# A new order and PSUM plan for the six-layer loop of a fused transformer kernel, with wide gate products and warming products in its first part

## The chip, the cores and the metric

The kernel runs on one core of a Trainium2 chip. The metric is the device time of one execution in microseconds; the median of three runs of the kernel before is 3013.07 (3012.09 to 3014.18). The engines are named as in the profile: PE is TensorE (PEld its weight loads), DVE is VectorE, ACT is ScalarE, POOL is GpSimd, SP is SyncE, which here only issues DMAs.

## The reference

```python
# x, ctx: (64 sequences, 64 tokens, 128)
# 1. one mLSTM-like cross attention: q = layernorm(x), k = v = ctx, 4 heads of 32
ig, fg = concat(q, k, v) @ igate + b, concat(q, k, v) @ fgate + b
D = exp(log_D - rowmax(log_D));  C = (q k^T / sqrt(32)) * D      # causal, 64 x 64
h = C / max(|sum C|, exp(-max)) @ v;  x = x + norm_per_head(h) * scale
# 2. x = x + ffn(layernorm(x)), where ffn is six layers of
y = attn(shift(x)) + y    # 16 heads of 64, l2norm(q), l2norm(k), rotary, window of 32
y = ffn(shift(y)) + y     # layernorm, 128 -> 2 x 341, a * gelu(gate), 341 -> 128
```

All is float32. `shift` moves the second half of the channels by one token.

## The kernel before, in words

The 4096 tokens are 32 tiles of 128 (two sequences each). Two tiles make a quad (the code's pair p, with a = 0 or 1 for its tiles), so a layer has NQUAD = 16 quads and six layers have 96. The residual stream lies transposed in SBUF (`xT`), 256 columns for a quad.

The first part (to about 150 us) has no loops on the chip. Eight units of 512 tokens pass through layer norm and gate products (called stage A in the prediction); a scan over time follows; then eight units pass through the mixing (stage C: `weight_rows`, `weighted_scores`, `mixed_values`, `mixed_size`, `mixed_norm` and so on, with the next layer norm as its tail). `bias_products` (L543) multiplies the layer norm's shift with w1 of all layers, `add_biases` (L1251) adds that to the biases, and `scale_w1` (L1108) scales w1 by the gain.

The second part is a software pipeline written out by hand. Each engine has a function `step(k, q, L)`: a list of calls in a fixed order, each on behalf of a quad k, k-1, ..., k-5. The first steps of a layer are unrolled (they also split the new weights into a high and a low part), the others run in a loop on the engine (`Fori`), and a loop over layers stands around both. An engine takes its calls strictly in this order; a call waits on semaphores for the data it needs. On TensorE a call also has a list of waits that say when its PSUM bank is free, which `free(pe, ...)` issues. What happens to a quad p, tile a:

- `project(p, a, u)` (L655, matmuls L669 to L671): 512 columns of q, k, q, k, v, v for u = 0 to 5, three products each. I write P(a,u).
- ScalarE `square_qk` (L1012), VectorE `rotary` (two passes, L1416 and L1419) and `sum_squares` (L1406), then nine small Newton operations (`norm_op`); POOL `rotary_sum` (L426) and `scale_qk` (L435).
- `transposes` T(a,u) (L681), ScalarE `evacuate_t` (L1031) and `evacuate_v` (L1021).
- `scores` (L692, L698), VectorE `row_max`, `row_shift`, ScalarE `exponent` (L1040), VectorE `row_sum`, `row_inverse`, POOL `normalise` (L444), `prob_transposes` (L711), ScalarE `evacuate_pt` (L1049), `values` (L729), ScalarE `evacuate_ot` (L1060), `out_product` (L742), VectorE `residual`.
- the feed-forward part: ScalarE `ffn_input`, `ffn_centre`, `ffn_square`, `ffn_var`, `ffn_ln`, `ffn_rstd`, VectorE `ffn_scale`, three `ffn_up` (L771), three `ffn_gelu` (L1106, with a table load ahead of the first), three `ffn_hidden`, `ffn_down` (L784), VectorE `ffn_residual`.

PSUM has eight banks: P[0] to P[2], T0, S0 and S1 (together S_), O0 and O1. `UNIT[a][u]` says in which bank P(a,u) lies, `TURN[a][u]` the same for the transposes, `UPB`, `WOB`, `CEB`, `DNB` for the feed-forward part and the output product. `exp_ln_tables` (L852) loads ScalarE's exp and ln tables back once a step.

## Time and profile before

| | |
|---|---|
| median of three runs | 3013.07 us |
| the profiled execution | 3015.32 us, its span 3013.5 us |
| PE busy | 2836.8 us, 94% |
| DVE busy | 2627.5 us, 87% |
| POOL busy | 2347.8 us, 78% |
| ACT busy | 2316.3 us, 77% |
| chain that ended last | PE 73%, ACT 12%, issue 9% |
| DMA | 28.27 MB, mean 9 GB/s |

Busy is the time in which an engine had an instruction in it; TensorE's records overlap, so the distance between two starts tells more than a duration. In a timeline a row is: start, duration, engine, line, operation, output and inputs, count, and in brackets the idle time before it with what ended it. Records of one kind merge into one row.

### The profile page before, as it was taken

Reading aid. Unit: us, or ns where it says so; the run is one execution under the profiler, and the core shown is the slowest. Engines: PE = TensorE matmul, PEld = TensorE weight load, DVE = VectorE, ACT = ScalarE, POOL = GpSimd, SP = SyncE. Lnnn points to the kernel's source line nnn. Section 1 sums busy time; section 2 is a strip of 40 time slices with the busy share of each in tenths; the row PEclk is TensorE's granted clock in tenths of the full one; section 3 lists DMA queues with packets and bytes.
Section 4 is the critical chain, followed back from the end, with each engine's and each line's share of the span. In section 5 each row is a group of like instructions: output and inputs, shape, how many; then the busy total and the mean of one; then the engine's idle time right before and its main releaser. Section 6 shows DMA issues by size and latency. Waiting matters only on the chain.

```text
span 3013.5 us, 107450 instructions
## 1 busy us (share of the span) xinstructions
PE 2836.8 (94%) x38748; PEld 2298.8 (76%) x38748; DVE 2627.5 (87%) x4740; ACT 2316.3 (77%) x4228; POOL 2347.8 (78%) x2199
## 2 busy tenths in 40 slices
PE   7889999999999999999999999999999999999998
PEld 6767777777777777777777777777777777777776
DVE  5589898998989898988989898898989898988985
ACT  3467878878787878778787878878787887788785
POOL 1588888887888887788887878787788888787883
PEclk9599999999999999999999999999999999999999
DMA  4000000000000000000001000000000000000001
GB/s 134 23 2 2 0 0 0 0 14 26 1 0 0 0 14 25 2 0 0 0 2 37 2 0 0 0 1 14 26 1 0 0 1 14 5 1 0 0 0 29
DMA packets 23086, 28.27 MB, mean 9 GB/s; under 512 B 6480, under 2 KB 19792, under 8 KB 22096
## 3 DMA queue, kind: packets, MB, share of 16 engines
q1 hardware_dynamic: 22864, 25.34, 2.7%
q8 instruction: 136, 2.23, 0.3%
q14 instruction: 86, 0.70, 0.1%
HBM read 23.24 MB, written 2.10 MB: 8 GB/s over the span
## 4 chain that ended last, share of the span: by engine, by line
PE 73%; ACT 12%; issue 9%; DVE 3%; POOL 2%; ACTq 1%; DMA 0%; POOLq 0%; SPq 0%; DVEq 0%
PE o L742 10%; PE s L698 6%; PE s L711 6%; PE p L669 4%; PE p L681 4%; PE o L784 4%; PE o L729 3%; ACT vt L1021 3%; PE p L670 3%; PE p L671 3%; PE o L681 3%; PE s L681 3%; PE p L771 3%; PE o L771 2%; ACT oT L1060 2%
## 5 line engine op out<-in xcount | busy, mean ns | idle before, releaser
L426 POOL TENSOR_TENSOR arena<-arena 128x512 f32<-128x512 f32 x768 | 968.1, 1281 | 27.2 <-POOL xs_lo L415 19.6
L435 POOL TENSOR_TENSOR arena<-arena,rinv 128x512 f32<-128x512 f32 x768 | 778.1, 1044 | 187.5 <-DVE rinv L1445 168.8
L444 POOL TENSOR_TENSOR es<-es,sinv 128x1024 f32<-128x1024 f32 x192 | 365.5, 1903 | 285.7 <-DVE sinv L1486 285.7
L1406 DVE TENSOR_REDUCE ss<-sq 128x8 f32<-128x512 f32 x768 | 504.1, 677 | 1.3 <-ACT sq L1012 1.3
L669 PE MATMUL p<-w_hi,xs_hi 128*128 128x512 f32 x576 | 283.0, 491 | 115.0 <-ACT vt L1021 82.7
L1416 DVE TENSOR_TENSOR arena<-p,tabs 128x512 f32<-128x512 f32 x288 | 197.1, 684 | 198.3 <-ACT sq L1012 198.2
L742 PE MATMUL o<-oT,wo_s 128*128 128x256 f32 x1536 | 347.1, 379 | 0.0
L1012 ACT ACTIVATE sq<-p 128x512 f32<-128x512 f32 x288 | 177.1, 615 | 193.6 <-PE p L671 193.0
L742 PEld LDWEIGHTS o<-oT,wo_s 128*128 128x128 f32 x1536 | 291.3, 190 | 43.2
L1040 ACT ACTIVATE es<-es 128x1024 f32<-128x1024 f32 x192 | 202.5, 1055 | 97.4 <-DVE es L1469 97.2
L1460 DVE TENSOR_REDUCE smax<-s 128x16 f32<-128x1024 f32 x192 | 235.0, 1224 | 9.1 <-PE s L698 8.9
L669 PEld LDWEIGHTS p<-w_hi,xs_hi 128*128 128x128 f32 x576 | 109.4, 190 | 173.4 <-ACT vt L1021 122.5
L1477 DVE TENSOR_REDUCE ssum<-es 128x16 f32<-128x1024 f32 x192 | 233.2, 1215 | 1.1 <-ACT es L1040 1.1
L670 PE MATMUL p<-w_lo,xs_hi 128*128 128x512 f32 x576 | 230.5, 400 | 0.0
L1469 DVE TENSOR_TENSOR es<-s,smax 128x1024 f32<-128x1024 f32 x192 | 230.1, 1199 | 0.0
L698 PEld LDWEIGHTS s<-kT,qT 64*64 64x64 f32 x12288 | 196.6, 134 | 43.5 <-issue 43.5
L671 PE MATMUL p<-w_hi,xs_lo 128*128 128x512 f32 x576 | 229.0, 398 | 0.0
L1049 ACT COPY pT<-s 128x1024 f32<-128x1024 f32 x192 | 194.4, 1012 | 40.1 <-PE s L711 40.1
L729 PE MATMUL o<-pT,vt 64*64 64x64 f32 x12288 | 223.9, 222 | 0.0
L698 PE MATMUL s<-kT,qT 64*64 64x64 f32 x12288 | 223.0, 221 | 0.0
L711 PE MATMUL s<-ident,es 128*128 128x128 f32 x1536 | 204.7, 276 | 5.4 <-POOL es L444 5.3
L1060 ACT COPY oT<-o 128x512 f32<-128x512 f32 x384 | 208.0, 603 | 0.0
(232 smaller groups left out, 7443.1 us busy)
## 6 DMA issues: line engine op xcount, KB each, us to landing
w_raw<-in_wqkv SPq DMA_DIRECT2D x6, 1536.0 KB, 7.2
wo_s<-in_wo SPq DMA_DIRECT2D x6, 512.0 KB, 3.7
out_x<-xtok SPq DMA_DIRECT2D x8, 256.0 KB, 3.0
w_raw<-in_w SPq DMA_DIRECT2D x6, 341.0 KB, 4.0
xtok<-in_x SPq DMA_DIRECT2D x3, 512.0 KB, 7.2
arena<-in_ctx SPq DMA_DIRECT2D x3, 512.0 KB, 7.1
w_s<-in_w SPq DMA_DIRECT2D x6, 192.0 KB, 2.4
oT<-in_w SPq DMA_DIRECT2D x3, 341.0 KB, 6.8
```

What stands on the lines that cost most here:

```text
L426: gps.tensor_tensor(ad[:, c, :], cr[:, c, :], ur[:, c, :], ALU.add).then_inc(add_done, 1)
L435: gps.tensor_tensor(g3(ad[:, c, :], DH), g3(ad[:, c, :], DH), bc(rinv[:, 8 * c:8 * c + 8], DH), ALU.mult).then_inc(rv_done, 1)
L444: gps.tensor_tensor(g3(es[:, a, :], S), g3(es[:, a, :], S), bc(sinv[:, a, :], S), ALU.mult).then_inc(pn_ready, 1)
L669: mm(bk[:], xh, wh, start=True, stop=False)
L670: mm(bk[:], xh, wl, start=False, stop=False)
L671: mm(bk[:], xl, wh, start=False, stop=True).then_inc(qkv_mm, 1)
L681: last = nc.tensor.transpose(bk[:, k * 128:(k + 1) * 128], ad[:, 4 * a + u, k * 128:(k + 1) * 128], ident[:])
L698: last = mm(SC[h][HALVES[x], c:c + 64], qT[HALVES[h], a, K, s * 64:s * 64 + 64], kT[HALVES[h], a, K, s * 64:s * 64 + 64], start=False, sto ...
L711: last = nc.tensor.transpose(S_[:, b * 128:(b + 1) * 128], es[:, a, b * 128:(b + 1) * 128], ident[:])
L729: last = mm(OT[s][HALVES[h], K * 64:K * 64 + 64], vt[HALVES[s], a, hd * DH:(hd + 1) * DH], pT[HALVES[s], a, c:c + 64], start=True, stop=True)
L742: last = mm(WOB[:, 0:256], wo_s[:, k, :], oT[:, k, :], start=(k == 0), stop=(k == 7))
L1406: v.tensor_reduce(ss[:, 8 * c:8 * c + 8], g3(sq[:, u, :], DH), AX_X, ALU.add).then_inc(ss_red, 1)
```

## The change

Steady loop: the calls inside `step` on TensorE, ScalarE, VectorE and POOL are put in another order, with other banks, and the waits for free banks follow. `ffn_up` and `ffn_hidden` 1 and 2 now work on quad k-4, `ffn_rstd` on k-5 (ScalarE's count). No operation of the loop is added or removed.

First part: the gate products are two products of 512 columns onto eight rows, followed by a copy (`keep_rows`) and four small transposes; `log_weights` on VectorE is replaced by two products of 512 columns in `weight_rows`, and the exponential reads PSUM; the context copy moves from ScalarE to VectorE and the normalising pass from VectorE to POOL; buffers move; `warm(n)` issues n products of 512 columns in bf16 whose result nobody reads. The bias products move from the end of this part into the second step of the second part. The scaling of w1 for the first layer moves ahead, the table load is left out in steps without a gelu, and w1 of layer 0 is loaded once.

```diff
-        UNIT = ((P[0], P[1], S0, O1, P[2], P[0]), (O0, T0, P[1], T0, P[1], S1))
-        TURN = ((T0, P[2], O0, S1), (P[1], O1, P[1], S1))
-        UPB = (O0, P[1], P[2])
-        WOB, CEB, DNB = O1, T0, O1
+        UNIT = ((T0, O0, O1, P[0], P[0], P[1]), (P[2], O0, T0, P[2], P[1], S0))
+        TURN = ((P[2], P[1], P[2], O0), (P[2], O1, O0, O1))
+        UPB = (P[0], S1, P[1])
+        WOB, CEB, DNB = O1, T0, P[2]
...
+                sp.wait_ge(vec_ready, L + 1)
                 sp.wait_ge(w1_ready, L + 1)
                 sp.dma_start(w1_raw[:], w1[bass.ds(L + 1, 1)].rearrange("o p n -> (o p) n")).then_inc(ld_w1, 16)
```

POOL's step (k is one more than the quad whose projections run):

```diff
                 stationary_lo(k - 1, 0, local(q, 1))
                 split_lo_at(q, 2, L, 3)
+                rotary_sum(k - 2, 1, 2)
+                split_lo_at(q, 2, L, 2)
                 scale_qk(k - 2, 0, 0)
...
                 scale_qk(k - 2, 1, 1)
-                scale_qk(k - 2, 1, 2)
-                stationary_lo(k - 1, 1, local(q, 1))
                 split_lo_at(q, 2, L, 5)
                 rotary_sum(k - 2, 1, 3)
+                scale_qk(k - 2, 1, 2)
                 scale_qk(k - 2, 1, 3)
+                stationary_lo(k - 1, 1, local(q, 1))
                 rotary_sum(k - 1, 0, 0)
                 rotary_sum(k - 1, 0, 1)
                 rotary_sum(k - 1, 0, 2)
+                normalise(k - 2, 0)
                 rotary_sum(k - 1, 0, 3)
                 rotary_sum(k - 1, 1, 0)
                 split_lo_at(q, 1, L, 0)
-                normalise(k - 2, 0)
+                normalise(k - 2, 1)
                 rotary_sum(k - 1, 1, 1)
                 split_lo_at(q, 1, L, 1)
-                normalise(k - 2, 1)
-                rotary_sum(k - 1, 1, 2)
-                split_lo_at(q, 1, L, 2)
```

TensorE, first part:

```diff
+            def warm(n):
+                for k in range(n):
+                    mm(OT[0], identb[:], identb[:].unsqueeze(1).broadcast_to([128, 4, 128]), start=True, stop=True)
...
-                for k in range(4):
-                    o = SC[u % 2][:, 8 * k:8 * k + 8]
-                    mm(o, xlT[u][:, k * 128:(k + 1) * 128], wg[:, 0, :], start=True, stop=False)
-                    last = mm(o, cT[u][:, k * 128:(k + 1) * 128], wg_kv[:], start=False, stop=True)
+                mm(SC[u % 2][0:8, :], wg[:, 0, :], xlT[u], start=True, stop=False)
+                mm(SC[u % 2][0:8, :], wg_kv[:], cT[u], start=False, stop=True).then_inc(gates_mm, 1)
+            def gate_transposes(u):
+                pe.wait_ge(rows_kept, u + 1)
+                for k in range(4):
+                    last = nc.tensor.transpose(OT[u % 2][:, 8 * k:8 * k + 8], graw[u % 2][0:8, k * 128:(k + 1) * 128], ident[0:8, 0:8])
+            def bias_products_at(q, L, *before):
+                if not opening(q, 1) or not isinstance(L, int) or L > 0:
+                    return
+                free(pe, before)
...
+                            last = mm(TURN[0][0][0:FCH[c], j:j + 1], w1_all[layer][:, o:o + FCH[c]], shift, start=True, stop=True)
+                pe.wait_ge(vec_ready, 1)
...
+                for h in range(2):
+                    chosen = ident[:, 64 * h + 8 * u:64 * h + 8 * u + 8].unsqueeze(2).broadcast_to([128, 8, 64])
+                    mm(TP[h][:, :], gro[:, 3, :], chosen, start=False, stop=True, skip_group_check=True)
...
+            warm(10)
...                         # warm(6), warm(4) in units 0 and 1; warm(4) twice around the scan
-            bias_products(range(0, 4))
             x1_transposes(UNITS - 2)
-            bias_products(range(4, DEPTH))
+            pe.wait_ge(x1_kept, UNITS - 1)
+            warm(12)
             x1_transposes(UNITS - 1)
```

TensorE's step, new (the old one is printed above, from L787; only the calls and the bank waits that the prediction speaks of):

```diff
+                project(k, 0, 0, ..., [(rope_done, k - 1, 8 * k - 1)])
+                ffn_up(k - 4, 1, ..., [(pt_evac, k - 2, 2 * k - 2), (h_ready, k - 5, 3 * k - 13)])
+                project(k, 0, 1, ..., [(ot_evac, k - 2, 2 * k - 2), (rope_done, k - 1, 8 * k - 2)])
+                bias_products_at(q, L, [(rope_done, k - 1, 8 * k)])
+                transposes(k - 1, 0, 0, [(rope_done, k - 1, 8 * k)])
+                project(k, 0, 2, ...)
+                transposes(k - 1, 0, 1, [(v_evac, k - 1, 4 * k - 1)])
+                project(k, 0, 3, ...)
+                transposes(k - 1, 0, 2, [(te_done, k - 1, 8 * k - 7)])
+                ffn_centre(k - 3, [(rope_done, k, 8 * k + 1), ...])
+                transposes(k - 1, 0, 3, [(rope_done, k, 8 * k + 2), (ot_evac, k - 2, 2 * k - 2)])
+                ffn_up(k - 4, 2, ..., [(te_done, k - 1, 8 * k - 6), (h_ready, k - 5, 3 * k - 12)])
+                transposes(k - 1, 1, 0, [(te_done, k - 1, 8 * k - 5)])
+                scores(k - 1, 0, [(v_evac, k - 1, 4 * k)], [(h_ready, k - 4, 3 * k - 10), (pt_evac, k - 2, 2 * k - 2)])
+                transposes(k - 1, 1, 1, [(rope_done, k, 8 * k + 3), (ot_evac, k - 2, 2 * k - 2)])
+                ffn_var(k - 3)
+                project(k, 0, 4, ...)
+                transposes(k - 1, 1, 2, [(te_done, k - 1, 8 * k - 4)])
+                project(k, 0, 5, ..., [(h_ready, k - 4, 3 * k - 9), (te_done, k - 1, 8 * k - 6)])
+                transposes(k - 1, 1, 3, [(te_done, k - 1, 8 * k - 2)])
+                project(k, 1, 0, ...)
+                project(k, 1, 1, ...)
+                scores(k - 1, 1, [(s_sub, k - 1, 2 * k - 1)])
+                out_product(k - 2, ...)
+                prob_transposes(k - 1, 0, [(s_sub, k - 1, 2 * k)])
+                project(k, 1, 2, ...)
+                ffn_down(k - 4, ...)
+                values(k - 1, 0, ...)
+                project(k, 1, 3, ..., [(ffn_done, k - 4, k - 3), (rope_done, k, 8 * k + 5)])
+                prob_transposes(k - 1, 1, [(pt_evac, k - 1, 2 * k - 1)])
+                project(k, 1, 4, ..., [(v_evac, k, 4 * k + 2)])
+                ffn_up(k - 3, 0, ...)
+                project(k, 1, 5, ..., [(pt_evac, k - 1, 2 * k)])
+                values(k - 1, 1, [(ot_evac, k - 1, 2 * k - 1)])
```

ScalarE's step, new (its k is one more than TensorE's; the splits of the weights are left out), and VectorE's (same k as TensorE's):

```diff
+  stationary_hi(k-1,0) ffn_rstd(k-5) exponent(k-3,1) evacuate_pt(k-3,0) ffn_input(k-4) square_qk(k-2,1,2)
+  evacuate_v(k-2,0,0) evacuate_v(k-2,0,1) square_qk(k-2,1,3) evacuate_pt(k-3,1) evacuate_ot(k-3,0)
+  ffn_gelu(k-5,0) evacuate_ot(k-3,1) square_qk(k-1,0,0) evacuate_v(k-2,1,0) ffn_gelu(k-5,1)
+  evacuate_v(k-2,1,1) square_qk(k-1,0,1) evacuate_t(k-2,0,0) square_qk(k-1,0,2) evacuate_t(k-2,0,1)
+  square_qk(k-1,0,3) evacuate_t(k-2,0,2) evacuate_t(k-2,0,3) ffn_square(k-4) ffn_gelu(k-5,2)
+  exp_ln_tables(k-5) evacuate_t(k-2,1,0) stationary_hi(k-1,1) ffn_ln(k-4) evacuate_t(k-2,1,1)
+  evacuate_t(k-2,1,2) exponent(k-2,0) evacuate_t(k-2,1,3) square_qk(k-1,1,0) square_qk(k-1,1,1)
...
+  add_biases_at rotary(k,0,0) sum_squares(k,0,0) rotary(k,0,1) sum_squares(k,0,1) ffn_hidden(k-4,1)
+  rotary(k,0,2) rotary(k,0,3) row_max(k-1,0) ffn_hidden(k-4,2) row_shift(k-1,0) sum_squares(k,0,2)
+  sum_squares(k,0,3) row_sum(k-1,0) rotary(k,1,0) row_inverse(k-1,0) row_max(k-1,1) ffn_scale(k-3)
+  row_shift(k-1,1) rotary(k,1,1) residual(k-2) row_sum(k-1,1) row_inverse(k-1,1) sum_squares(k,1,0)
+  ffn_residual(k-4) sum_squares(k,1,1) sum_squares(k,1,2) rotary(k,1,2) sum_squares(k,1,3)
+  newton_ops(k) rotary(k,1,3) ffn_hidden(k-3,0)
```

## Rows read from the trace of the kernel before

**Rows 1.** Output products (L742) of the whole run: durations, first and last start

```profile
L742 PE MATMUL o<-oT,wo_s x1536: 377/379/483, 211.2 to 2990.3; 128*128 128x256 f32 x192
```

**Rows 2.** Busy time by window: PE, PEld, DVE, ACT, POOL, clock, DMA

```profile
1199.83:1228.92 29.09, 28.06 (x386) 22.73 (x385) 26.20 (x48) 23.16 (x43) 23.50 (x22) 1.00 0.01 2
```

**Rows 3.** What ended TensorE's idle time before L669: us, times

```profile
  ACT vt L1021: 205.2, 182
```

**Rows 4.** Timeline of TensorE in and around one step

```profile
1209.99 3.62 PE L742 MATMUL o<-oT,wo_s 128*128 128x256 f32 x16
1213.44 1.04 PE L711 MATMUL s<-ident,es 128*128 128x128 f32 x8
...
1221.64 0.50 PE L669 MATMUL p<-w_hi,xs_hi 128*128 128x512 f32 x1
...
1223.63 0.50 PE L669 MATMUL p<-w_hi,xs_hi 128*128 128x512 f32 x1 [1.02 <-ACT vt L1021]
...
1224.43 0.60 PE L681 MATMUL t<-ident,arena 128*128 128x128 f32 x4
1224.78 0.48 PE L669 MATMUL s<-w_hi,xs_hi 128*128 128x512 f32 x1
...
1228.71 0.60 PE L681 MATMUL p<-ident,arena 128*128 128x128 f32 x4
1229.24 0.39 PE L692 MATMUL s<-band,twin 64*128 64x512 bf16 x2
```

**Rows 5.** Timeline of ScalarE ahead of the same gap

```profile
1218.22 1.01 ACT L1049 COPY pT<-s 128x1024 f32<-128x1024 f32 x1 [0.41 <-PE s L711]
1219.13 1.08 ACT L1060 COPY oT<-o 128x512 f32<-128x512 f32 x2
1220.08 0.62 ACT L1021 COPY vt<-p 128x512 f32<-128x512 f32 x1
1220.56 0.49 ACT L1106 ACTIVATE fh<-p,vecs 85x256 f32<-85x256 f32 x1
1221.07 1.28 ACT L854 ACT_TABLE_LOAD   x1
1222.36 0.30 ACT L1002 CAST xs_hi<-xT 64x128 fp32r x1
...
1222.99 0.58 ACT L1021 COPY vt<-p 128x512 f32<-128x512 f32 x1
```

**Rows 6.** Timeline of POOL in the same step

```profile
1220.69 7.05 POOL L435 TENSOR_TENSOR arena<-arena,rinv 128x512 f32<-128x512 f32 x7 [1.82 <-DVE rinv L1445]
```

**Rows 7.** Timeline of TensorE at the end of a layer

```profile
1074.27 0.50 PE L669 MATMUL p<-w_hi,xs_hi 128*128 128x512 f32 x1 [4.23 <-issue]
```

**Rows 8.** First part: two windows as in rows 2, two rows of TensorE's timeline

```profile
0.00:50.00 50.00, 38.12 (x172) 34.85 (x172) 28.87 (x62) 20.09 (x57) 9.53 (x19) 1.00 0.68 201
...
100.00:150.00 50.00, 37.70 (x614) 35.15 (x610) 23.72 (x66) 21.24 (x57) 26.43 (x25) 0.57 0.09 33
...
19.28 1.09 PE L518 MATMUL p<-ident,arena 128*128 128x128 f32 x4
...
21.57 0.57 PE L540 MATMUL s<-fh,qT 128*128 128x8 f32 x2
```

**Rows 9.** Timeline of VectorE: mixed_size of three units in a row

```profile
87.82 0.24 DVE L1340 SCALAR_TENSOR_TENSOR fh<-o,fh 128x8 f32<-128x8 f32 x2 [1.38 <-PE o L604]
...
94.98 0.23 DVE L1340 SCALAR_TENSOR_TENSOR fh<-o,fh 128x8 f32<-128x8 f32 x2
...
104.16 0.24 DVE L1340 SCALAR_TENSOR_TENSOR fh<-o,fh 128x8 f32<-128x8 f32 x2 [1.39 <-PE o L604]
```

**Rows 10.** Timeline of TensorE: last bias products, first projection

```profile
139.79 4.56 PE L550 MATMUL p<-vecs_all,oT 128*128 128x1 f32 x24
...
150.10 0.77 PE L669 MATMUL p<-w_hi,xs_hi 128*128 128x512 f32 x1 [4.80 <-POOL xs_lo L415]
```

More of the change, by code:

```diff
@@ L627, in _ @@
                     gate_products(u - 2)
+                if unit(u - 3):
+                    gate_transposes(u - 3)
+            pe.wait_ge(gates_kept, 2 * UNITS)
+            warm(4)
             pe.wait_ge(scan_step, 4)
@@ L905, in _ @@
                     keep_norm(u - 1)
+                if unit(u - 2):
+                    keep_rows(u - 2)
             act.wait_ge(scan_step, 1)
@@ L1303, in _ @@
             ts(gro[:, 5, :], gro[:, 4, :], -1.0, None, ALU.mult).then_inc(scan_step, 1)
-            def log_weights(u):
-                if not unit(u):
-                    return
-                dve.wait_ge(rows_mm, u + 1)
-                if u == 0:
-                    dve.wait_ge(a_kept, 1)
-                since(dve, mixed_mm, u - 2)
-                for k in range(2):
-                    a = heads(a_tok, u)[:, k, :]
-                    last = tt(g3(gexp[u % 3][:, k * 512:(k + 1) * 512], S), g3(TP[k][:], S), bc(a, S), ALU.add)
-                last.then_inc(g_added, 1)
             def weighted_scores(u):
@@ L1385, in _ @@
                 x1_variance(i - 2)
-                log_weights(i + 2)
                 x1_sum_of(i - 1)
@@ L1394, in _ @@
                        ALU.mult).then_inc(tabs_ready, 1)
-                    v.tensor_copy(ss[:, 0:1], ones[:, 0:1]).then_inc(small_ready, 1)
-            add_biases()
             def sum_squares(p, a, u):
@@ L1576, in step @@
                 rotary(k, 1, 3)
-                ffn_hidden(k - 3, 2)
+                ffn_hidden(k - 3, 0)
             dve.wait_ge(x1_kept, UNITS)
```

294 lines of the change are left out of this document (151 added, 143 removed).

## The prediction

> **What bounds the kernel now.** The first view is the step itself. Output products (L742) run from 211.2 to 2990.3 us, 96 groups, so 95 intervals of 29.25 on average [rows 1]; inside one layer the interval is 29.09, and the window of exactly one step shows TensorE busy 28.06 of it, VectorE 26.20, POOL 23.50, ScalarE 23.16 [rows 2]. TensorE is the engine to watch, and what it waits for is the question. The list of waits for the projections gives it: idle 205.2 us in 182 waits until ScalarE's copy of v (L1021) [rows 3]. The timeline of TensorE shows the place: P(0,0), the first projection of a step, starts at 1221.64, the second, P(0,1), only at 1223.63, 1.99 later; the next one takes 0.80 to its successor (1223.63 to 1224.43), so 1.19 us is lost there, a little more than the idle column's 1.02, because a matmul's record overlaps the next [rows 4]. Of the smaller gaps I take the largest: scores starts 0.53 after the transposes where the same four transposes pass in 0.35 to 0.36, so 0.17 [rows 4]; two more of 0.08 and 0.15 are of the same kind. TensorE's own work is therefore 29.09 - 1.19 = 27.90 a step by the one clear pause, and 29.09 - 1.59 = 27.50 by all of them. Next I read who is late: ScalarE's timeline in that gap [rows 5]. It works without a pause: pT copy 1218.22 (0.91 to the next start), oT copy 0.95, v copy 0.48, third gelu 0.51, table load 1.28, stationary cast 0.63, and then the v copy of 0.58 that frees the bank of P(0,1) at 1223.57. The pT copy itself had idled 0.41 for prob_transposes(·,1), the second attention transposes on TensorE (L711), which end at about 1218.18. So there is a ring: P(0,1) to the end of those transposes on TensorE, then 5.4 us on ScalarE, then P(0,1) again. TensorE has only some 4.5 us of its own between them (P(1,4) 0.78, ffn_up 0.68, P(1,5) 0.9, values 1.2, P(0,0) 0.8, read in the same timeline).
>
> **The steady step after the change.** No operation is added or removed in it, so TensorE keeps 27.5 to 27.9. What changes is what stands between the ring's ends. On TensorE, behind prob_transposes(k-1,1), now stand P(1,4) 0.78, ffn_up(k-3,0) 0.67, P(1,5) 0.90, values(k-1,1) 1.20, P(0,0) 0.80 and ffn_up(k-4,1) 0.67: 5.02 us until P(0,1). On ScalarE the copy of v for (1,0) is gone from that stretch. P(0,1) is in bank O0 and waits for evacuate_ot(·,1); before that, in order, come the pT copy 0.91, evacuate_ot(·,0) 1.08 in full, the table load 1.28, gelu 0 0.38, and evacuate_ot(·,1) 1.08, with about 0.2 for two handoffs, 4.94 [rows 5]. The transposes' record outlasts their slot by 0.17, so the ring needs 5.10 against 5.02: period 27.50 + 0.08 = 27.6.
>
> I then laid TensorE's 33 pieces end to end from the duration rows, P(0,0) at 0, and walked the other engines' lists beside them, a handoff costing 0.1 and TensorE's results coming 0.17 to 0.24 after their slot. What each thin place has to spare: T(0,3) behind rotary(k,0,1) 0.3; scores(0) behind the fourth evacuate_t 0.2; P(0,5) behind ffn_hidden(k-4,2) 0.2; scores(1) behind exponent(k-1,0) and the last evacuate_t 0.1; prob_transposes(0) behind row_shift(k-1,1) 0.2 and behind POOL's normalise 0.9; P(1,3) behind ffn_residual 0.4; prob_transposes(1) behind normalise(k-1,1) 0.4; P(1,5) behind the pT copy 0.1; values(1) behind evacuate_ot(k-1,0) 0.0. The eight transposes have most room: scale_qk runs seven pieces in 7.05 [rows 6], starts 0.3 us after the Newton steps and is ready 1 to 2 us ahead of each. VectorE, with 26.20 of work, closes its own round at 26.9. So no single wait holds TensorE by more than 0.1, but nine have less than 0.5 to spare, and a copy of 0.6 can take 0.7 beside other traffic. All hit costs at most some 0.8; none costs 0. I take 27.65 (bounds 27.5 and 28.5). Gain 1.44 a step; of the 95 intervals I count 93 (the last two are in the drain): 134 us.
>
> The ends of a layer keep their cost. At 1074.27 TensorE has stood 4.23 us for "issue" [rows 7], four times in the run, each where the loop over layers begins a new round; the loops are the same. POOL's split of w_lo moves (piece 2 behind piece 3, both ahead of scale_qk): 1.3 us later in one step in 16, in the shadow of that same pause. SyncE waits once more (vec_ready) ahead of the load of w1, with the load of w2 queued behind it; both are needed four steps later. 0, bounds -5 and +10.
>
> **Before the first projection** (150.10, [rows 10]). Stage A, eight units to 54.5 us. TensorE is the limit: a gate product (two records, 0.57, the next one 0.43 later) stands eight times in a unit, 3.4 us, and two groups of four transposes add 1.9, together 5.3. Four transposes last 1.09 where they last 0.60 later, so TensorE is at its lower level, 1.2 GHz, whatever the clock column of that window says (1.00) [rows 4, 8]. After the change a unit has two 512-column products. At the upper level 256 columns of the same type take 0.43 (3.45 for the eight of L742 [rows 4]), so 1.7, plus eight full transposes 0.7 and four small ones 0.2 to 0.4: 2.8 us. VectorE then decides: five passes over 128x512, each 0.60 to the next (estimated from the 0.57 to 0.69 that such passes take all over the trace), a small add, and one wait for ScalarE, 3.4 us a unit against 5.3. Eight units give 15, less 2 for the ten warming products ahead of the first: -13. At the lower level a unit would take 2 x 1.72 + 2.0 + 1.1 = 6.5 us, +10. I take -12, as the new work is dense and wide.
>
> Stage C, the eight units to 130 us. log_weights leaves VectorE (1.2 us), but where it stood VectorE waits anyway: at 104.16 it has idled 1.39 for mixed_values [rows 9]. The unit is a ring, weighted_scores, mixed_values, size, square, sum, rate, norm. From 94.98 to 104.16, with TensorE at the lower level in mixed_values, it took 9.2; from 87.82 to 94.98, with that product at the upper level, 7.2 and no wait for TensorE [rows 9]. So it gets shorter only if TensorE is fast: 7.0. TensorE gets 1.7 us more work a unit here (at the upper level), which leaves it hardly a pause, while the clock of 100 to 150 us was 0.57 [rows 8]; I expect it up. Seven periods, 8.4 on average before (58.8 us), 7.1 after: -9; the new products for three units are in the chain ahead of the first, +3.
>
> Tail. The first projection stands at 150.10 after an idle time of 4.80 [rows 10]. The gain scaling of w1 (one ScalarE pass, some 0.8) and an idle table load (1.28) leave the chain to it, and bias products no longer hold up two groups of transposes (up to 3); twelve warming products may hold one (up to 2). -4, bounds -2 and -5. First projection: 150 - 12 - 9 + 3 - 4 = 128, bounds 117 and 162.
>
> **Bias products in the second step.** 36 products; 12 of them (x24 records) took 4.56 us at the lower level, so 13.4 in all, half of that at the upper [rows 10]. They wait for count 8 of the rotations, all eight of step 0; VectorE's next work, the first rotation of step 1, stands behind add_biases, and TensorE's transposes behind vec_ready. So nothing covers them: +7 to +14, I take +10. Drain: the same chain of residual, norm, gelu, down product; 0, bounds -3 and +3.
>
> **A rule weighed.** The ring stands or falls with the table load ahead of gelu 0. In [rows 5] a load begins at 1221.07 and the next instruction at 1222.36, 1.29 later: it costs its own 1.28 and nothing else. The Trainium skill (ScalarE: Activation LUTs, "What ACT_TABLE_LOAD costs") says that a switch costs the load of about 1.28 us and a drain of about 1.38 besides. By that the ring would need 6.5 us against 5.02, a step 29.0, and the sum 2993. The trace contradicts it.
>
> **The sum**, against the profiled execution (3015.3): 3015.3 - 134 - 22 + 10 = 2869. It stands 2.2 above the median of the runs shown (3013.07), so 2867 for a median.
>
> **Rivals.**
> 1. Half of the thin places hold: a step is 28.3. 93 x 0.65 = 60 us dearer: 2927. For it: nine places under 0.5 us. Against: the old step has such a seam too, ScalarE from 1218.22 to 1223.57 back to back, and nothing was lost on top of its sum [rows 5].
> 2. TensorE stays at the lower level in stages A and C. A becomes +10 for -12, C loses its 9 back, the bias group costs 14 for 10: 2867 + 22 + 9 + 4 = 2902. For it: TensorE was busy all through stage A and stayed low. Against: that work was 8 columns wide.
> 3. The table load, now in the ring, empties ScalarE as well: taken at as much again as its own 1.28, the ring needs 6.4 against 5.02, a step is 28.9, and the time 2867 + 93 x 1.25 = 2983. For it: the old ring held the load back to the exp and ln tables (L854), not the one ahead of gelu. Against: the starts of [rows 5]. (This is the rule above.)
> 4. Slower. VectorE becomes the ring: it now has ffn_hidden(k-4,1) and (k-4,2) between the rotations and row_shift, each waiting for a gelu that waits for ffn_up, and scores and prob_transposes wait for row_shift. If each of its four waits for TensorE (scores twice, output, down product) is exposed by 0.85, a step is 26.2 + 3.4 = 29.6, and 93 x 0.5 = 47 more: 3013 + 47 - 12 = 3048. It decides from 0.75 us a wait (29.2). For it: VectorE has 1.3 us a step to spare. Against: in the walk these waits sum to 0.5.
> 5. The reordering does nothing, the pause only moves: 29.0 a step, 2867 + 93 x 1.35 = 2993.
>
> **Chances.** Forecast 0.62; rival 1 0.18; rival 2 0.11; rivals 3 and 5 0.04; rival 4 0.05. The low end is a step of 27.5 and a first projection at 117: 2867 - 14 - 11 = 2842, and a cheap bias group, 2838. The high end takes in rival 2 and most of the way to rival 1: 2922. No change means within 0.2% (6 us), which is what a measurement of this kernel can tell; rivals 3 and 5 can only land there by the prologue failing too: faster 0.93, same 0.02, slower 0.05.
>
> **What would show it.** Output products 27.6 to 27.7 apart; the idle in front of L669's P(0,1) under 0.2; TensorE busy over 98% of a step; VectorE and ScalarE with the same work a step; first projection near 128; four transposes in the first 50 us lasting 0.6, not 1.1; VectorE idle 8 to 12 us in front of the bias adds; output product 0 about 70 us behind the first projection (61.1 before). A step over 28.2 with a new releaser in front of TensorE makes the forecast wrong, and names the thin place.

## The result: 2923.6 us, and where it went

| | before | after |
|---|---|---|
| median (lowest to highest), 4 runs each | 3013.62 (3012.09 to 3014.84) | 2923.55 (2921.68 to 2925.66) |
| profiled execution, its span | 3015.3, 3013.5 | 2925.7, 2923.9 |

The ratio after to before is 0.9698, 95% interval 0.9684 to 0.9712: 90 us faster, 57 us short of the forecast of 2867, and 1.5 us above its range of 2838 to 2922. The run falls into three parts by the source rows of the output products and the ends of the spans. Up to output product 0: 211.2 before, 220.8 after, +9.6 where -12 was forecast. From the first to the last record of these products: 2779.1 before, 2678.4 after, -100.7 where -134 was forecast. Behind them: +1.5 for 0. These parts are of the profiled execution, the longest of the four runs of after; where other executions with the same first part differ, it is said below.

The page after and the output products' source row (busy time and share of each engine; the chain that ended last, by engine; first and last start), which answer to [rows 1]:

```profile
PE 2822.6 (97%) x38755; PEld 2289.1 (78%) x38755; DVE 2682.8 (92%) x4723; ACT 2308.3 (79%) x4230; POOL 2362.8 (81%) x2207
...
PE 89%; DVE 4%; issue 3%; ACT 2%; POOL 1%; DVEq 0%; ACTq 0%; POOLq 0%
...
L779 PE MATMUL o<-oT,wo_s x1536: 379/379/793, 220.8 to 2899.2; 128*128 128x256 f32 x192
```

Five windows after (columns as in [rows 2]): half a millisecond of steady steps, one step from P(0,0) to P(0,0), the two windows of [rows 8], and the end of stage C.

```profile
1000.00:1500.00 500.00, 492.10 (x6734) 403.89 (x6733) 477.21 (x829) 412.98 (x748) 423.77 (x395) 1.00 0.02 6
1220.90:1248.95 28.05, 27.83 (x384) 22.92 (x385) 26.96 (x48) 23.35 (x44) 23.58 (x22) 1.00 0.00 0
0.00:50.00 50.00, 36.05 (x138) 14.74 (x139) 32.90 (x63) 20.18 (x56) 18.27 (x27) 0.90 0.66 194
100.00:150.00 50.00, 29.70 (x504) 21.79 (x503) 25.44 (x62) 20.07 (x59) 26.34 (x27) 0.67 0.09 33
110.00:137.00 27.00, 14.96 (x212) 11.49 (x213) 13.53 (x33) 9.00 (x29) 14.85 (x13) 0.51 0.16 60
```

TensorE is busy 99% of the step, VectorE 96%: its 48 instructions take 26.96 us where they took 26.20 [rows 2]. The timeline of TensorE after, around the start of a step, answers to [rows 4]:

```profile
1247.59 1.16 PE L766 MATMUL o<-pT,vt 64*64 64x64 f32 x64
1248.95 0.49 PE L706 MATMUL t<-w_hi,xs_hi 128*128 128x512 f32 x1 [0.20 <-issue]
1249.28 0.40 PE L707 MATMUL t<-w_lo,xs_hi 128*128 128x512 f32 x1
1249.52 0.39 PE L708 MATMUL t<-w_hi,xs_lo 128*128 128x512 f32 x1
1249.75 1.03 PE L808 MATMUL s<-fxn,w_s 128*128 128x256 f32 x4
1250.42 0.58 PE L706 MATMUL o<-w_hi,xs_hi 128*128 128x512 f32 x1
...
1255.76 0.60 PE L718 MATMUL p<-ident,arena 128*128 128x128 f32 x4
1256.29 0.39 PE L729 MATMUL s<-band,twin 64*128 64x512 bf16 x2
```

P(0,1), now at 1250.42, starts right behind ffn_up: the pause of 1.19 us is gone. In its place at the head of the step stand 0.20 us for "issue", ahead of P(0,0) (1248.95). The forecast had none there, as at 1221.64 [rows 4] the values' record runs straight into P(0,0). But that step is the first round of its loop, ahead of which no jump back stands. In the later rounds of the kernel before, 0.14 to 0.16 us of issue stand there too (0.25 once a layer), and the wait at P(0,1) is shorter by about as much, 0.80 for 1.02:

```profile
1280.05 0.49 PE L669 MATMUL p<-w_hi,xs_hi 128*128 128x512 f32 x1 [0.15 <-issue]
...
1281.82 0.50 PE L669 MATMUL p<-w_hi,xs_hi 128*128 128x512 f32 x1 [0.80 <-ACT vt L1021]
```

In after, the seam ahead of scores is still there, 0.53 from the transposes' start. Inside a layer the output products are 27.97 to 28.10 apart where the step stands in the loop, and 27.78 in most of the steps written out behind a layer's end (two of five take 28.05).

Ahead of the steps, first VectorE (the last gate addition of stage A; mixed_size of unit 0 and of the last three units, [rows 9]; the bias adds), then TensorE (first projection and bias products, [rows 10]):

```profile
52.37 0.26 DVE L1293 TENSOR_TENSOR arena<-o,fh 128x16 f32<-128x16 f32 x2 [0.48 <-PE o L561]
...
71.40 0.24 DVE L1372 SCALAR_TENSOR_TENSOR fh<-o,fh 128x8 f32<-128x8 f32 x2 [8.46 <-PE o L634]
...
107.38 0.24 DVE L1372 SCALAR_TENSOR_TENSOR fh<-o,fh 128x8 f32<-128x8 f32 x2 [0.33 <-PE o L634]
116.02 0.24 DVE L1372 SCALAR_TENSOR_TENSOR fh<-o,fh 128x8 f32<-128x8 f32 x2 [1.68 <-PE o L634]
124.65 0.24 DVE L1372 SCALAR_TENSOR_TENSOR fh<-o,fh 128x8 f32<-128x8 f32 x2 [1.68 <-PE o L634]
...
178.98 0.17 DVE L1304 TENSOR_TENSOR vecs_all<-p,vecs_all 128x12 f32<-128x12 f32 x1 [13.93 <-PE p L577]
```

```profile
141.42 0.77 PE L706 MATMUL t<-w_hi,xs_hi 128*128 128x512 f32 x1 [2.48 <-issue]
...
165.11 2.44 PE L577 MATMUL p<-vecs_all,w_raw 128*128 128x1 f32 x12 [3.01 <-DVE arena L1448]
167.40 4.70 PE L577 MATMUL p<-vecs_all,pT 128*128 128x1 f32 x24
171.96 6.98 PE L577 MATMUL p<-vecs_all,oT 128*128 128x1 f32 x36
```

The first projection is at 141.42 (150.10 before, 128 forecast), and output product 0 follows 79.4 behind it (61.1 before, 70 forecast). From 165.11 to 178.94 TensorE runs bias products and nothing else, at a granted clock of 0.50, and VectorE idles 13.93. Four kernels of the experiments have the same first part (a_unroll, a_flat, a_actmore, a_dvemore). In them the first projection is at 138.7 to 143.0 and output product 0 follows 74.8 to 78.1 behind it: this execution of after is the longest of the five there, by 1.3 to 4.6 us. In a_flat the products take 11.92 at a granted clock of 0.59. Below, "before" and "after" are these two kernels; medians are set against 2923.6, or against the runs of before on the same chip (3014 to 3015).

### The profile page after: what moved, and what is told of

It reads as the page before. It is cut to its first block, busy times and chain, and to the rows that moved or that the text cites. A ratio compares the mean times of both kernels' runs of the same rounds, so it can differ in the third digit from the quotient of the medians.

```text
span 2923.9 us, 107356 instructions
## 1 busy us (share of the span) xinstructions
PE 2822.6 (97%) x38755; PEld 2289.1 (78%) x38755; DVE 2682.8 (92%) x4723; ACT 2308.3 (79%) x4230; POOL 2362.8 (81%) x2207
## 4 chain that ended last, share of the span: by engine, by line
PE 89%; DVE 4%; issue 3%; ACT 2%; POOL 1%; DVEq 0%; ACTq 0%; POOLq 0%
PE o L779 11%; PE s L735 7%; PE o L766 7%; PE o L718 6%; PE s L748 6%; PE p L718 6%; PE p L808 5%; PE p L706 5%; PE p L707 4%; PE p L708 4%; PE p L821 4%; PE s L808 3%; PE t L706 2%; PE o L706 2%; PE o L707 2%
## 5 line engine op out<-in xcount | busy, mean ns | idle before, releaser
L779 PE MATMUL o<-oT,wo_s 128*128 128x256 f32 x1536 | 358.0, 386 | 0.0
L779 PEld LDWEIGHTS o<-oT,wo_s 128*128 128x128 f32 x1536 | 284.7, 190 | 41.5
L706 PE MATMUL p<-w_hi,xs_hi 128*128 128x512 f32 x576 | 289.0, 502 | 5.8 <-DVE arena L1448 4.3
L718 PEld LDWEIGHTS p<-ident,arena 128*128 128x128 f32 x1536 | 192.2, 142 | 59.0 <-POOL arena L443 4.2
L718 PE MATMUL o<-ident,arena 128*128 128x128 f32 x1536 | 236.7, 277 | 1.4 <-ACT kT L1074 0.5
L718 PE MATMUL p<-ident,arena 128*128 128x128 f32 x1536 | 232.6, 274 | 4.0 <-POOL arena L443 1.7
L718 PEld LDWEIGHTS o<-ident,arena 128*128 128x128 f32 x1536 | 182.7, 141 | 48.3 <-POOL arena L443 4.0
L766 PEld LDWEIGHTS o<-pT,vt 64*64 64x64 f32 x12288 | 197.4, 135 | 22.3 <-issue 19.6
```

What stands on the lines that cost most here:

```text
L706: mm(bk[:], xh, wh, start=True, stop=False)
L718: last = nc.tensor.transpose(bk[:, k * 128:(k + 1) * 128], ad[:, 4 * a + u, k * 128:(k + 1) * 128], ident[:])
L766: last = mm(OT[s][HALVES[h], K * 64:K * 64 + 64], vt[HALVES[s], a, hd * DH:(hd + 1) * DH], pT[HALVES[s], a, c:c + 64], start=True, stop=True)
L779: last = mm(WOB[:, 0:256], wo_s[:, k, :], oT[:, k, :], start=(k == 0), stop=(k == 7))
```

## Experiments

**1. Which half of the change gains.** b_plan takes the kernel before and gives it only the four step orders and the bank plan of after (and leaves out the table load in the few steps without a gelu).

> The kernel before, to the start of its steps, with the four step orders and the bank plan (UNIT, TURN, UPB, WOB, CEB, DNB) of the kernel after; gate products narrow, log weights on VectorE, bias products where they were in the kernel before, no filler products. Theory (the gain is the steps'): step 29.09 -> 27.98 as in the kernel after, -103 us; output product 0 near 150.1 + 65 = 215 (the fill of the kernel after without its 14 us of bias products), some 4 us later than before: 3013 - 103 + 4 = 2914, range 2908 to 2922, so faster than the kernel after by up to 15 us. Rival (the parts ahead of the steps carry some of the gain): slower than the kernel after, 2925 to 2945.

Measured: 2916.9 (2914.3 to 2917.8), ratio 0.9675 [0.9659, 0.9691]. Steps of 27.97, output product 0 at 210.5. The orders and banks together, without the other edits, give 98 us, more than the whole change; neither was tried without the other.

a_biastail takes after and puts the bias products back:

```
+            bias_products_at(range(0, 4))
             x1_transposes(UNITS - 2)
-            pe.wait_ge(x1_kept, UNITS - 1)
-            warm(12)
+            bias_products_at(range(4, DEPTH))
             x1_transposes(UNITS - 1)
...
-                bias_products_at(q, L, [(rope_done, k - 1, 8 * k)])
```

> The kernel after with the bias products back at their old place: four layers of them ahead of x1 transposes 6, two behind them in place of the 12 filler products, the adds on VectorE right behind. Theory: the second step loses its 13.8 us, and the tail gains at most 2 (TensorE idles 7.3 us between mixed values 7 and x1 transposes 6): first projection 141 to 144, output product 0 at 207 to 210 instead of 220.8, 2923.5 - 12 = 2911 (2908 to 2915). Rival, the bias products hide something that then waits (VectorE's chain to the rotations of step 1 is late by itself): gain only 3 to 6, 2918 to 2921. Rival of the other side: the tail slides by the products at half clock, 13 us, and nothing is gained: 2922 to 2925.

Measured: 2912.3 (2905.8 to 2913.0), ratio 0.9652 [0.9636, 0.9668], 11 us faster than after, as the first theory said. First projection 143.59 (+2.2), output product 0 at 206.7 (-14.1). So from first projection to output product 0 the move into the second step costs 79.4 - 63.1 = 16.3 in the profiled execution of after, 11.7 against a_flat and a_unroll (74.8), and the tail gives 2.2 of it back. What is left of the edits ahead of the steps is b_plan against this kernel, 4.6 us. The forecast had 22 for them, with the bias products out of the tail.

**2. The ring.** Three kernels take the kernel before and relieve P(0,1) on ScalarE, with the old banks. b_vcopy moves one line:

```
                 evacuate_v(k - 2, 0, 1)
+                evacuate_v(k - 2, 1, 0)
                 ffn_gelu(k - 5, 2, opening(q, 5), L)
...
                 stationary_hi(k - 1, 1, local(q, 1), settled)
-                evacuate_v(k - 2, 1, 0)
```

> The kernel before with one ScalarE instruction moved in its step: the third v copy (evacuate_v(k-2,1,0)) runs ahead of the third gelu, the table load and the stationary cast instead of behind them. Nothing else changes. Ring theory (the forecast's): P(0,1) no longer waits, TensorE's pause of 1.19 us goes and its own length shows; step 29.09 -> 27.9 (bounds 27.7 to 28.2), 93 steps, 3013 - 111 = 2902 (2885 to 2930), idle before P(0,1) below 0.2. Rival, the pause moves: gelu 3 and the table load are now later by one copy, 0.6 us, and something on ScalarE or VectorE holds the step at 28.5 to 29.1: 2958 to 3013.

Measured: 3119.4, ratio 1.0345 [1.0328, 1.0362], steps of 30.20: 105 us slower than before, and both theories fell. ScalarE around that copy:

```profile
1229.11 0.62 ACT L1021 COPY vt<-p 128x512 f32<-128x512 f32 x1
1230.86 0.59 ACT L1021 COPY vt<-p 128x512 f32<-128x512 f32 x1 [1.13 <-PE o L729]
1231.34 0.47 ACT L1106 ACTIVATE fh<-p,vecs 85x256 f32<-85x256 f32 x1
1231.83 1.28 ACT L854 ACT_TABLE_LOAD   x1
1233.12 0.30 ACT L1002 CAST xs_hi<-xT 64x128 fp32r<-64x128 f32 x1
...
1234.25 1.07 ACT L1060 COPY oT<-o 128x512 f32<-128x512 f32 x2
```

The copy writes vt, which the values of this step (L729) still read, so it cannot run before them, and what stands behind it in the queue waits too. TensorE pays one product later, at P(0,3), whose bank the second oT copy frees:

```profile
1231.50 0.50 PE L669 MATMUL p<-w_hi,xs_hi 128*128 128x512 f32 x1
...
1235.37 0.50 PE L669 MATMUL o<-w_hi,xs_hi 128*128 128x512 f32 x1 [1.34 <-ACT oT L1060]
```

b_gelu moves the third gelu and the table load two places later, right behind the copy:

> The kernel before with the third gelu and the table load moved behind the stationary cast and the third v copy (two places later on ScalarE), nothing else. Read from the kernel with the v copy moved ahead: its P(0,1) waits no more, but the v copy waits 1.1 us for the values of the step to free vt, and P(0,3) then waits 1.3 to 2.1 us for the second copy of oT, which stands behind gelu, table load, cast and square; step 30.20. Theory (the second oT copy takes over): here the chain from the values' end is v copy, gelu, table load, square, oT copies, one cast (0.6 us) shorter, so P(0,3) waits 0.7 to 1.5: step 29.4 to 29.7, 3040 to 3070, slower than before although its idle before P(0,1) is gone. Rival (only the v copy's wait did harm, it does none here): 27.9 to 28.3, 2905 to 2940.

Measured: 3071.5, ratio 1.0187 [1.0171, 1.0203], steps of 29.70, the wait at P(0,3) 0.83 us. The second oT copy takes over, as the theory said, 1.5 us above its range. b_late gives ScalarE after's order at this place, and VectorE does the third hidden product one step later:

> The kernel before, its TensorE and GpSimd orders and its bank plan unchanged, with ScalarE's order put as the kernel after has it at this place: cast, third v copy, first square, second oT copies, then the third gelu, and the table load only ahead of evacuate_t(k-2,1,0); VectorE's third ffn_hidden moves into the next step, behind its first sum of squares. Theory (gelu and table load out of the chain between the values and the second oT copy are the whole of it): idle before P(0,1) and P(0,3) under 0.3, step 27.9 to 28.4, 2905 to 2950. Rival (with the old banks the third gelu now keeps a bank or VectorE's late rotations do): 28.6 to 29.5, 2970 to 3050.

Measured: 3099.1, ratio 1.0280 [1.0264, 1.0295], steps of 30.01; slower than either theory allowed. The waits at P(0,1) and P(0,3) are gone. The largest is now at the transposes T(0,1), whose bank in the old plan is free only after the third hidden product on VectorE, which this edit itself made later (ffn_var waits another 0.3 for ffn_square, which the moved table load put off):

```profile
1223.93 0.65 PE L681 MATMUL p<-ident,arena 128*128 128x128 f32 x4 [1.28 <-DVE fh L1514]
```

Three products of the old plan hang behind one stretch of ScalarE. None of these orders clears all three; the new orders with the new banks do (b_plan). That the old banks allow no such order is not shown: only these three were tried, and the new orders not with the old banks.

**3. How near the other rings are.** a_actmore adds a ScalarE copy between the first gelu and evacuate_ot(k-3,1), a_dvemore a second sum of squares on VectorE.

> The kernel after with one more ScalarE copy (128x512, about 0.57 us) in each step, between the first gelu and the second copy of oT, in the ring that set the pace before; it reads a constant and writes a spare buffer. Theory (ScalarE's ring has slack, 79 per cent busy): at most half of it shows, step 27.98 -> 28.0 to 28.2, 2923 to 2945. Rival (ScalarE's ring is the next limit, with no slack): the whole 0.57 shows, +53: 2965 to 2980.

> The kernel after with one more VectorE reduction (the sum of squares of unit (0,3) a second time, 128x512 to 128x8, about 0.6 us) in each step; its result goes to a spare buffer. Theory (TensorE bounds, VectorE has 1.25 us of slack a step by its busy time): 0 to 0.2 us a step, 2923 to 2942. Rival (VectorE's ring is as long as TensorE's, the busy share of 95 per cent leaves no room in its order): 0.4 to 0.6 a step, 2960 to 2980.

Measured: 2946.8 (ratio 0.9773 [0.9758, 0.9788]) and 2943.0 (0.9766 [0.9751, 0.9781]), 23 and 19 us above after. They came out 2 and 1 us above their theories' ranges (2945, 2942), far from the rivals' 2965 and 2960. In the looped step of the first the theory's share shows, 28.11 (+0.13) for a copy that takes 0.51 to the next start. Most steps written out take 28.11 as well, for 27.78 in after, so it is ScalarE's ring that sets the pace there: P(0,1), which waits for the second oT copy, is the place where TensorE loses the time. The rest is around the layer ends: the interval ahead of the one with the long pause, 29.1 in after, is 30.3 to 32.1 in four of the five. The second has steps of 28.15 (+0.17) for a reduction of 0.60. So TensorE bounds after, but both others follow 0.4 us behind its looped step, each worked out as what was added less what showed.

VectorE's ring holds something that no run moved. In 88 of the 96 quads of after (5 in before) one of the nine Newton operations, on 128x64, lasts over 1.0 us instead of 0.20 to 0.23. A GpSimd pass starts with it or up to 0.23 us ahead, and both end within 0.1 us of each other (after, VectorE and GpSimd; then before):

```profile
1414.34 1.33 DVE L1459 TENSOR_SCALAR nwt<-ss 128x64 int32<-128x64 int32 x1
1414.33 1.29 POOL L434 TENSOR_TENSOR arena<-arena 128x512 f32<-128x512 f32 x1 [0.28 <-POOL xs_lo L423]
...
1392.93 0.20 DVE L1430 TENSOR_SCALAR nwt<-ss 128x64 int32<-128x64 int32 x1
```

The nine take 2.9 to 3.1 us in a looped step for 2.2 before, which accounts for the 0.76 by which VectorE's busy time a step grew. In a_dvemore it is the next operation, L1466, that lasts 1.32, so the 0.4 holds with the collision in both. What the ring would be without it is open.

**4. The 0.20 us at the head of the step.** a_unroll puts two steps into a round of TensorE's loops, a_flat writes the looped steps of layers 1 to 5 out, b_unroll does in the kernel before what a_unroll does.

```
-                with pe.Fori(5, NQUAD) as q:
-                    step(NQUAD * L + q, q, L)
+                step(NQUAD * L + 5, 5, L)
+                with pe.Fori(3, NQUAD // 2) as r:
+                    step(NQUAD * L + 2 * r, 2 * r, L)
+                    step(NQUAD * L + 2 * r + 1, 2 * r + 1, L)
```

> The kernel after with TensorE's loops over the steady steps holding two steps a round instead of one (the odd step of each layer stands ahead of the loop); order, banks and waits are the same, the other engines' loops too. Theory (each round of TensorE's loop costs 0.2 us ahead of its first product, seen as 27.98 in the loop against 27.78 in the steps written out): half of 66 rounds go, -0.1 us a step in the mean, and steps between two of one round are 27.8: 2923.5 - 7, range 2914 to 2919. Rival (the 0.2 us are not the loop's, or some other engine's loop round sets them): same, 2922 to 2925.

> The kernel after with the 11 looped steps of layers 1 to 5 written out on TensorE (layer 0 keeps its loop). Theory (a round of TensorE's loop costs 0.20 us, a written-out step none): steps of 27.78 there, 55 rounds x 0.20 = 11 us less, 2912 (2908 to 2917). Rival (long code is not free: its loading shows as idle time put down to issue, like the 4 us at the layer ends, inside the layers too): steps of 27.78 with pauses between, 2925 to 2960.

> The kernel before with two steps a round in TensorE's loops. In its trace P(0,0) follows the values without a gap, while in the kernel after 0.17 to 0.20 us of issue stand there, once a round. Theory (where a later wait in the step, P(0,1)'s, takes up what the round costs, fewer rounds give nothing): same, 3011 to 3016, step 29.09. Rival (the round costs 0.2 us in this kernel too): -5, 3006 to 3010.

Measured: a_unroll 2918.9 (2915.5 to 2921.0), ratio 0.9682 [0.9668, 0.9695], its intervals 27.78 and 28.06 in turn. a_flat 2912.3 (2909.9 to 2914.9), 0.9655 [0.9639, 0.9671]: 27.77 or 27.78 wherever the loop was, 11 us less, and no pause for code although its page shows 292 packets of instructions for 136. b_unroll 3015.3, 1.0003 [0.9993, 1.0013], steps of 29.09 as before. So a loop round costs TensorE 0.20 us in after and nothing in before, where the wait behind it takes it up. It could be read there all the same: what b_unroll's expectation says of the trace of before, that P(0,0) follows without a gap, holds for the first round of a loop alone.

**5. Stage A.** a_poolorder swaps two calls on GpSimd, centre_values(u - 1) ahead of x_norm(u).

> The kernel after with two GpSimd operations swapped in stage A: centre_values(u-1) ahead of x_norm(u) instead of behind it. Theory (x_centre takes 1.59 us instead of 0.69 because GpSimd's centre_values starts in the same moment, and the ring through it sets 4.62 us a unit): x_centre 0.69 again, 3.7 us a unit, gate transposes end 6 to 7 us earlier (45 to 46 instead of 52.3), total -4 to -7: 2917 to 2920. Rival (the 1.59 us are the operation's own, by its buffers, or the ring is set elsewhere): x_centre stays 1.59 or the unit stays at 4.3 to 4.6; same, 2922 to 2925.

First after: GpSimd's pair, and VectorE's x_centre (L1274), which works on 128x512 like its neighbours of 0.69.

```profile
25.10 1.04 POOL L372 TENSOR_TENSOR sq<-sq,fh 128x512 f32<-128x512 f32 x1 [4.46 <-ACT fh L922]
26.10 1.05 POOL L366 TENSOR_TENSOR arena<-arena,fh 128x512 f32<-128x512 f32 x1
```

```profile
25.05 0.69 DVE L1284 COPY kT<-p 128x512 f32<-128x512 f32 x1
26.10 1.59 DVE L1274 TENSOR_TENSOR sq<-xtok,fh 128x512 f32<-128x512 f32 x1 [0.36 <-ACT fh L903]
...
30.72 1.59 DVE L1274 TENSOR_TENSOR sq<-xtok,fh 128x512 f32<-128x512 f32 x1 [0.40 <-ACT fh L903]
```

Then a_poolorder:

```profile
25.92 0.69 DVE L1274 TENSOR_TENSOR sq<-xtok,fh 128x512 f32<-128x512 f32 x1 [0.46 <-ACT fh L903]
...
30.05 0.68 DVE L1274 TENSOR_TENSOR sq<-xtok,fh 128x512 f32<-128x512 f32 x1
...
33.77 0.68 DVE L1274 TENSOR_TENSOR sq<-xtok,fh 128x512 f32<-128x512 f32 x1
```

Measured in the profile: x_centre back at 0.69, units of 4.13 and 3.72 instead of 4.62, first projection at 137.2 instead of 141.4, span 4.8 shorter. As the first projection varies by 4.4 us between executions of after's first part, a distance inside stage A is the better measure: from the fourth x_centre to the last gate addition it is 25.5 in all five kernels with the swap (this one and the four below that hold it), and 28.3 to 30.0 in the seven without it (30.0 in after). The medians, 2921.7 (2919.8 to 2923.0, ratio 0.9692 [0.9677, 0.9707]), lie between the two theories and too near to after's to show 4 us by themselves. The mechanism is shown, with 4.4 of the 10 us that stage A missed; its worth in the whole is inside the noise.

**6. Fillers, and the changes together.** a_nowarm removes the 40 filler products of after.

> The kernel after without its 40 filler products (warm does nothing). Theory A (they cost what they take and give back clock where TensorE bounds): stage A, which VectorE and ScalarE bound at 4.62 us a unit, loses nothing and starts earlier by up to 4 us; the gap of the scan and stage C at lower clock take 2 us more a unit: 2923.5 + 5, range 2918 to 2935. Theory B (the fillers are useless here): 2915 to 2921. Theory C (they carry the first 110 us of upper clock): stage C at 8.6 to 9.2 instead of 7.2 us a unit for five units, +10 and stage A +8: 2940.

Measured: 2922.1 (2918.0 to 2925.3), ratio 0.9693 [0.9677, 0.9709]. No difference from after can be seen; theory C is out, and A and B are not told apart (the median lies in A's range and 1 us above B's). best puts together what gained: bias products in the tail, two steps a round, centre_values first. best_nowarm is the same without its 28 fillers.

> The kernel after with the three single changes that gained: bias products in the tail, two steps a round in TensorE's loops, GpSimd's centre_values ahead of x_norm. Theory (they add up): -11 (bias) - 4.7 (loop) - 2 to -4.8 (stage A) from 2923.5: 2905, range 2902 to 2909. Rival (the fill of the pipeline ahead of the first output product takes back what stage A gives, as it is bound by VectorE there): 2908 to 2912.

> The same without the 28 filler products that are left. Theory (they give nothing): within 2 us of the kernel with them, 2903 to 2908. Rival (now that stage A is shorter, TensorE's clock bounds there, and the fillers hold it up): 5 to 10 us slower, 2910 to 2917.

Measured: best 2899.2 (2898.5 to 2903.3), ratio 0.9619 [0.9606, 0.9632], 24 us under after, the fastest of all and 3 us below its theory's range: the gains add up with some to spare. By the medians the three alone give 11.2, 4.7 and 1.9, together 17.8 of the 24.4; output product 0 of best is 6.9 us ahead of a_biastail's, so the swap in stage A is worth more there than its own median showed. best_nowarm 2931.2, 0.9720 [0.9706, 0.9733], 32 us slower than with fillers, which neither theory had. The loss is not where the fillers stood: its first projection is 3.6 us later, and then four intervals of layer 0 last 34.1 to 35.5. In each TensorE stands like this ahead of P(0,0):

```profile
359.17 0.79 PE L703 MATMUL t<-w_hi,xs_hi 128*128 128x512 f32 x1 [5.01 <-issue]
```

The page of this run counts 209 packets of instructions, that of best 173:

```profile
q8 instruction: 209, 3.42, 0.5%
```

Two more kernels tell position from clock: best_thin keeps the 28 instructions but makes each one column wide, best_nowarm1 has no fillers and one step a round.

> The combined kernel (bias products in the tail, two steps a round, centre_values first), each of its 28 filler products made one column wide: the same number of instructions, next to no work. Theory (code position: without the fillers four rounds of the two-step loop in layer 0 took 34 to 35 us, with 5 us of issue ahead of P(0,0), and 36 more packets of instructions were loaded): these rounds are 28.0 again, 2899 to 2906. Rival (the fillers' work, through TensorE's clock, is what counts): 2920 to 2932 as without them.

> The combined kernel without filler products and with one step a round in TensorE's loops, as the kernel after has. Theory (the 32 us lost without fillers were the two-step loop's rounds in layer 0): no step over 28.2 in layer 0, 2899 + 5 for the loops = 2904, range 2900 to 2910. Rival (fillers' work counts in the first part): first projection and fill later by 5 to 10 in all, 2910 to 2917, and over 2925 if the rounds of layer 0 are slow in this form too.

Measured: best_thin 2902.6 (2900.0 to 2903.2), ratio 0.9625 [0.9609, 0.9641], 173 packets; best_nowarm1 2906.1 (2905.6 to 2911.2), 0.9641 [0.9625, 0.9657]. Both as the first theories said. The work of the fillers gives 3.4 us by the medians (1.8 by the ratios), inside the intervals. What cost 32 was where the code of the two-step loop came to lie: from 330 to 480 us best_nowarm's instruction queue has 21 packets and best's 3, so parts of the code were loaded again. That it is the code's place, shifted by 28 instructions, rests on these runs; what boundary it crosses they do not show.

## Why the prediction was right or wrong, step by step

**The pause goes (right), by the reason given (half).** P(0,1) waits no more, TensorE is over 98% busy. ScalarE's and GpSimd's work a step is unchanged (23.35 and 23.58 us for 23.16 and 23.50). VectorE's is not: the same instructions take 0.76 us more, by the collision of experiment 3. But the ring was drawn through one product. Experiment 2 shows two more, P(0,3) behind the second oT copy and T(0,1) behind the third gelu, and that the v copy was tied to the values as well. The price of the reordering came out because the new plan clears all three at once, not because the one wait was cleared: by that reason alone b_vcopy was expected at 2902, and it took 3119. Rivals 3 and 5, at 2983 and 2993, are out: the table load in the ring costs its own time.

**TensorE's own work is 27.5 (wrong; +31 us).** This is the step of the prediction that failed most. It subtracted not only the clear pause, which gives 27.90, but all small seams of [rows 4], and started its sum from 27.50. The written-out steps of after, where nothing waits, take 27.78: of the 0.40 us counted as waits only 0.12 went, and the 0.17 ahead of scores is in after as it was. To that comes a term that the prediction did not have, the loop round of 0.20, covered before by the wait at P(0,1) (experiment 4). It was put at nothing because the step that was read is the one round without a jump ahead; every other looped step of the kernel before shows it. 27.78 + 0.20 = 27.98 for 27.65, 0.33 x 93 = 31: 0.28 by seams and 0.20 by the loop, less the 0.15 that the forecast had allowed for the ring and the thin places.

**Nine thin places, at most 0.1 each (right).** The walk held: TensorE's only idle time in the 28.05 us above is put down to issue. Experiment 3 measured the nearest of them, 0.4 us each for ScalarE and VectorE. Rival 1 named the right range (2927) by the wrong cause: a step of 28.3 from thin places, where 27.98 came from the seams and the loop. Rival 4, VectorE's ring at 29.6, is out; VectorE would have to be 0.4 us longer.

**The layer ends keep their cost (right in the sum, within 0.5 us each).** The interval with the long pause is 33.7 to 34.8 in after and 33.6 to 34.7 in before, for four of the five. Against 93 steps at 1.11 (103.2), the output products moved by 100.7, so all layer ends and the first and last intervals together became 2.5 us dearer. The long interval did not shrink with the step, and the one ahead of it takes 29.1 for 28.0; two steps behind the pause gave that back, 28.05 for 29.85 and 29.95.

**Before the first projection, -22 (wrong; -8.7, so +13).** Stage A: forecast -12, measured -2.2, by VectorE's last gate addition (L1293, the last one at 52.37; 54.56 before). TensorE rose to its upper level, as said (four transposes 0.60 at 12.94), but not for good. From 15.0 to 21.7 us its granted clock was 0.50: the first wide gate products took 1.88 and 1.92 (1.02 at the upper level), and VectorE idled 3.25 for the transposes behind them. So x_centre of the eight units starts 3.2, 3.7, 6.9, 3.7 and then three times 4.62 apart, for 3.4. The 4.62 hold the 0.90 by which x_centre met GpSimd's centre_values; without the collision units alternate between 4.13 and 3.72 (experiment 5). The rest I read from ScalarE's timeline, where x_mean stands behind the two copies of the unit before, a hand-over that the count of five passes left out; no run tested that. The chain of three row groups ahead of unit 0 came as forecast (+3.2 for +3). Stage C: seven periods of 7.6 on average for 7.1, as the granted clock was 0.51 from 110 to 137 us and the last two took 8.63: +3.5, a part of rival 2. Tail: -4.1 for -4.

**Bias products, +10 (right in the median, 11; 16.3 in the profiled execution).** The mechanism was right, nothing covers them, and VectorE idled 13.93 where 8 to 12 was said. The products took 13.8 at the lower level in this execution, near the 14 of rival 2 (three times the 4.56 of [rows 10] is 13.7, not 13.4), and 2.5 more went in filling up again. In a_flat and a_unroll they took 11.9 at a granted clock of 0.59 and nothing was added. Experiment 1 prices the placement at 11 us in the median.

**The sum again.** 31 (steps) + 13 (first projection) + 8 (79.4 for 71) + 2.5 (layer ends) + 1.5 (drain) = 56 of 57, all of the profiled execution against the 2869 forecast for it. Up to 5 of the 8 are this execution's own.

## What to carry to other kernels

A seam of 0.1 to 0.2 us in a busy engine's timeline is not a wait until a row names its releaser: take the step's floor from the clear pauses only. Where one engine waits for another, list every product that hangs behind the same stretch of the other's queue, and what the moved instruction itself overwrites, before pricing a move; an order that relieves one of three can cost 100 us. A cost that lies ahead of a wait takes no time until the wait is gone, so look for it (loop rounds) when the wait is to be removed, and in a round from the middle of the loop: the first has no jump ahead of it. When a new order leaves the instructions of an engine alone, compare their durations all the same: a small operation that now starts with another engine's pass can take six times as long. And when the code of a long loop changes in length or place, look for idle time put down to issue at the head of its rounds before judging the edit.

## What the runs showed of the hardware that was not expected

- Each jump back of TensorE's loop shows as 0.13 to 0.26 us of issue ahead of the next product, in both kernels. It costs 0.20 us of time (0.28 with two steps a round) when TensorE has no wait behind it, and 0 when one of 0.8 us follows.
- 28 instructions less ahead of a long loop made four of its rounds 6.1 to 7.5 us longer, with 36 more packets of instructions (209 for 173); with them back, one column wide, the pauses were gone.
- A VectorE pass over 128x512 with both operands in SBUF took 1.59 us instead of 0.69 when it started together with a GpSimd pass of 1.05, a delay of 0.90; a VectorE copy from PSUM beside GpSimd (25.05, above) kept its 0.69. A VectorE operation on 128x64 took 1.33 instead of 0.20 beside a GpSimd pass of 1.29 (1414.34, above), once a step.
- In b_vcopy the instruction behind the table load follows its start by 1.29 us (1231.83 to 1233.12). In after the load in the stretch that the forecast took for the tightest ring does the same, 1.30, ahead of the first gelu:

```profile
1247.27 1.28 ACT L1149 ACT_TABLE_LOAD   x1
1248.57 0.47 ACT L1149 ACTIVATE fh<-p,vecs 128x256 f32<-128x256 f32 x1
```

  The step of after is 27.98, with 0.4 us of room at this place (experiment 3). The Trainium skill (ScalarE: Activation LUTs, "What ACT_TABLE_LOAD costs") has a drain of about 1.38 us beside the load; by that, as an estimate, the step would be near 29. The measurements decide against it.
